# The tail of a four-layer FFN kernel: three instruction orders, two pairs of PSUM banks, and the place of the last layer's third product

## The edit

On VectorE the quantisation of z moves ahead of the first maximum of the Gelu chunks, and the addition of the third product goes from chunk 0 to chunk 2. On ScalarE the rounding of z (`tq`, `qz`) goes behind the first silu chunk. On TensorE the turn of `z2T` and `xcol` for the next tile goes into the second product of the pass before. The odd chunks of gate and up use `bh[0]` and `bh[1]`. The third product stands between chunks 1 and 2 of gate and up instead of ahead of them.

```diff
@@ -638,10 +638,10 @@
                         at_least(v, s_qh, 2 * i)
                     hk = hh[:, k * D:(k + 1) * D]
                     v.scalar_tensor_tensor(hk, bh[k % 2][:, :], sb2[:, 4:5], b1b[:, k * D:(k + 1) * D], ALU.mult, ALU.add).then_inc(s_hv, 1)
+                    if k == 1 and "A" in stages:
+                        quantise_z()
                     if k:
                         gelu_max(k - 1)
-                    if k == 2 and "A" in stages:
-                        quantise_z()
 
                 gelu_max(HC - 1)
                 v.wait_ge(s_hm, HC * i + HC)
@@ -655,7 +655,7 @@
                         at_least(v, s_i8, 2 * d)
                     v.wait_ge(s_sl3, HC * d + k + 1)
                     v.wait_ge(s_up, HC * d + k + 1)
-                    v.tensor_tensor(it[:, k * D:(k + 1) * D], sl[k % 2][:, :], bu[:, :], ALU.mult).then_inc(s_gv, 1)
+                    v.tensor_tensor(it[:, k * D:(k + 1) * D], sl[k % 2][:, :], (bu, bh[1])[k % 2][:, :], ALU.mult).then_inc(s_gv, 1)
                 if "C" in stages and k == 0:
                     v.wait_ge(s_sg3, c + 1)
                     v.wait_ge(s_t5, c + 1)
@@ -667,7 +667,7 @@
                     at_least(v, s_mz, c)
                     own_c(v.tensor_scalar(bz[2][:, :], bz[1][:, :], TINY, 16.0, ALU.max, ALU.mult))
                     v.reciprocal(bz[3][:, :], bz[2][:, :]).then_inc(s_bz, 1)
-                if "E" in stages and k == 0:
+                if "E" in stages and k == 2:
                     v.wait_ge(s_op3, e + 1)
                     v.tensor_tensor(tile_x(e), chan(bo), tile_x(e), ALU.add).then_inc(s_yo, 1)
                 if "C" in stages and k == 2:
@@ -744,19 +744,19 @@
                     act.wait_ge(s_hv, HC * i + k + 1)
                     hk = hh[:, k * D:(k + 1) * D]
                     act.activation(hk, hk, ACT.Gelu).then_inc(s_ge, 1)
-            if "A" in stages:
-                act.wait_ge(s_ca, CA * a + 3)
-                act.activation(tq[:, :], bz_t[:, :], ACT.Identity, bias=magic[:, 0:1], scale=stA[1 - slot][:, 2:3]).then_inc(s_mg, 1)
-                act.wait_ge(s_mg, a + 2)
-                at_least(act, s_t3, a)
-                act.activation(qz[:, :], tq[:, :], ACT.Identity, bias=magic[:, 1:2]).then_inc(s_qz, 1)
             if "D" in stages:
                 act.activation(warm[:, 1:2], magic[:, 0:1], ACT.Silu)
             for k in range(HC):
                 if "D" in stages:
                     act.wait_ge(s_gp, HC * d + k + 1)
                     at_least(act, s_gv, HC * d + k - 1)
-                    act.activation(sl[k % 2][:, :], bg[:, :], ACT.Silu).then_inc(s_sl3, 1)
+                    act.activation(sl[k % 2][:, :], (bg, bh[0])[k % 2][:, :], ACT.Silu).then_inc(s_sl3, 1)
+                if "A" in stages and k == 0:
+                    act.wait_ge(s_ca, CA * a + 3)
+                    act.activation(tq[:, :], bz_t[:, :], ACT.Identity, bias=magic[:, 0:1], scale=stA[1 - slot][:, 2:3]).then_inc(s_mg, 1)
+                    act.wait_ge(s_mg, a + 2)
+                    at_least(act, s_t3, a)
+                    act.activation(qz[:, :], tq[:, :], ACT.Identity, bias=magic[:, 1:2]).then_inc(s_qz, 1)
                 if "B" in stages and k < 2:
                     part = slice(k * HH, (k + 1) * HH)
                     act.wait_ge(s_hs, i + 1)
@@ -825,19 +825,25 @@
 
         def body(t, slot, stages):
             a, i, c, d, e = t + 1, t, t - 1, t - 2, t - 3
-            if "A" in stages:
-                pe.wait_ge(s_z2, a + 1)
+            def turn_mixed(n):
+                pe.wait_ge(s_z2, n + 1)
                 turn(lambda k: z2T[:, k, :], C, bz_t, ident, s_t1)
-                pe.wait_ge(s_xc, a + 1)
-                at_least(pe, s_xk, a)
-                at_least(pe, s_z3, c)
+                pe.wait_ge(s_xc, n + 1)
+                at_least(pe, s_xk, n)
+                at_least(pe, s_z3, n - 2)
                 turn(lambda k: xcol[:, k, :], C, bx, ident, s_t2)
+
+            more = "A" in stages and not (isinstance(a, int) and a == NT - 1)
+            if isinstance(t, int) and t == -1:
+                turn_mixed(0)
             for k in range(HC):
                 if "B" in stages:
                     if k == 0:
                         pe.wait_ge(s_e3, i + 1)
                         pe.wait_ge(s_wT, 16)
                     at_least(pe, s_hv, HC * i + k - 1)
+                    if "E" in stages and k < 2:
+                        at_least(pe, (s_sl3, s_gv)[k], HC * e + 4)
                     for q in range(C):
                         mm = pe.matmul(bh[k % 2][:, :], qzT[:, q, :], w1T[:, q, k * D:(k + 1) * D], start=(q == 0), stop=(q == C - 1))
                     mm.then_inc(s_hp, 1)
@@ -848,7 +854,7 @@
                         pe.wait_ge(s_z3, c)
                     pe.wait_ge(s_zst[1 - slot], ZST0 + 8 * (c - (1 - slot)) + 16)
                     turn(lambda n: r3[1 - slot][:, n, :], C, bx, ident, s_t5)
-            if "E" in stages:
+            def third_product():
                 pe.wait_ge(s_wT, 16 * 5)
                 pe.wait_ge(s_x2, min(t, NT) if isinstance(t, int) else t)
                 for q in range(F // P):
@@ -856,18 +862,27 @@
                         pe.wait_ge((s_t8, s_e8)[q // HT], 16 * e + 16)
                     mm = pe.matmul(bo[:, :], ibT[:, q, :], dT[:, q, :], start=(q == 0), stop=(q == F // P - 1))
                 mm.then_inc(s_op3, 1)
+
+            if "E" in stages and "D" not in stages:
+                third_product()
             if "D" in stages:
                 pe.wait_ge(s_e6, d + 1)
                 pe.wait_ge(s_wT, 16 * 4)
                 for k in range(HC):
-                    at_least(pe, s_sl3, HC * d + k)
+                    at_least(pe, s_sl3, HC * d + k - 1)
+                    if "B" in stages and k % 2:
+                        at_least(pe, s_hv, HC * i + 3)
                     for q in range(C):
-                        mm = pe.matmul(bg[:, :], mzT[:, q, :], gT[:, q, k * D:(k + 1) * D], start=(q == 0), stop=(q == C - 1))
+                        mm = pe.matmul((bg, bh[0])[k % 2][:, :], mzT[:, q, :], gT[:, q, k * D:(k + 1) * D], start=(q == 0), stop=(q == C - 1))
                     mm.then_inc(s_gp, 1)
-                    at_least(pe, s_gv, HC * d + k)
+                    at_least(pe, s_gv, HC * d + k - 1)
+                    if "B" in stages and k % 2:
+                        at_least(pe, s_hv, HC * i + 4)
                     for q in range(C):
-                        mm = pe.matmul(bu[:, :], mzT[:, q, :], uT[:, q, k * D:(k + 1) * D], start=(q == 0), stop=(q == C - 1))
+                        mm = pe.matmul((bu, bh[1])[k % 2][:, :], mzT[:, q, :], uT[:, q, k * D:(k + 1) * D], start=(q == 0), stop=(q == C - 1))
                     mm.then_inc(s_up, 1)
+                    if k == 1 and "E" in stages:
+                        third_product()
             if "A" in stages:
                 pe.wait_ge(s_qz, a + 1)
                 turn(lambda k: qz[:, k * P:(k + 1) * P], C, bf(bq), identb, s_t3)
@@ -888,8 +903,13 @@
                 for q in range(F // P):
                     if q % HT == 0:
                         pe.wait_ge(s_e4, 2 * i + q // HT + 1)
+                    if q == HT + 1 and more:
+                        turn_mixed(a + 1)
                     mm = pe.matmul(bo[:, :], qhT[:, q, :], w2T[:, q, :], start=(q == 0), stop=(q == F // P - 1))
                 mm.then_inc(s_op2, 1)
+            elif more:
+                pe.wait_ge(s_e3, a + 1)
+                turn_mixed(a + 1)
 
         passes(pe, body)
```

## The computation

```python
# L2: hidden 2048
h = gelu(bitlinear(x, w1, b1))        # activations rounded to int8 steps by row, weights to -1, 0, 1
x = x + bitlinear(h, w2, b2)
# L3: hidden 2048, blocks of 32 values share an exponent
gate = mx_linear(x, w_gate)
up = mx_linear(x, w_up)
x = x + mx_linear(silu(gate) * up, w_down)
```

## Baseline

| what | value |
|---|---|
| time, median of 3 runs | 2269.73 us (2268.09 to 2272.58) |
| the profiled execution's own time | 2272.49 us |
| its span | 2270.8 us |
| busy over the span: PE, DVE, ACT, POOL | 78%, 73%, 50%, 28% |
| three tile periods of the tail, 2008.09 to 2090.60 us | 82.51 us |
| in them, mean busy of one: PE, DVE, ACT, POOL | 21.94, 21.57, 20.19, 7.96 us |
| granted clock in them | 1.00, 0.94, 0.94 |

### Profiler output for the unedited kernel

How to read it: one execution, slowest core, us unless ns; L and a number is a source line. 1 busy time by engine, 2 the same in 40 slices (tenths; PEclk the granted TensorE clock), 3 DMA queues, 4 the chain that set the end, 5 groups by cost and what they waited for, 6 DMA issues and landing times.

```text
span 2270.8 us, 26133 instructions
## 1 busy us (share of the span) xinstructions
PE 1779.2 (78%) x7332; PEld 1161.0 (51%) x7332; DVE 1659.6 (73%) x2800; ACT 1127.5 (50%) x1756; POOL 629.2 (28%) x447
## 2 busy tenths in 40 slices
PE   2121999987999999996969898888886477778875
PEld 1111887764444444444757776776674233333331
DVE  7798796886889999996554467676665367777774
ACT  6788212102777777774421142434212577777760
POOL 0211322484444444444412010010000023322322
PEclk9555999998999999998989899999997699999997
DMA  5633221124898777847110112221422611111111
GB/s 167 240 121 106 71 84 33 29 29 121 250 283 230 205 190 191 226 104 249 66 42 0 45 58 91 72 83 59 128 72 63 143 29 47 46 46 46 45 39 33
DMA packets 245755, 237.47 MB, mean 105 GB/s; under 512 B 98143, under 2 KB 173550, under 8 KB 245504
## 3 DMA queue, kind: packets, MB, share of 16 engines
q1 hardware_dynamic: 225616, 202.28, 29.5%
q0 software_dynamic: 20016, 33.73, 7.7%
HBM read 250.82 MB, written 73.73 MB: 143 GB/s over the span
## 4 chain that ended last, share of the span: by engine, by line
PE 34%; DVE 27%; issue 11%; DMA 11%; ACT 10%; POOL 3%; SPq 3%; ACTq 0%; DVEq 0%; POOLq 0%
PE bank L2207 10%; PE bank L2098 5%; PE bank L2222 4%; POOL slots L1964 2%; DMA wt<-in_L_ffn_w_dram 2%; PE bank L2112 2%; PE bank L891 2%; PE bank L865 2%; PE bank L869 2%; PE bank L2203 1%; DVE nf L1180 1%; PE bank L2134 1%; DMA zg<-zrow,slot_token 1%; DVE XT L1300 1%; DVE wv L1319 1%
## 5 line engine op out<-in xcount | busy, mean ns | idle before, releaser
L2207 PE MATMUL bank<-ring_all,zTs 128*128 x640 | 291.2, 598 | 5.9 <-issue 5.6
L2002 POOL DMA_INDIRECT acc<-oe,slot_token x80 | 139.9, 1749 | 229.6 <-ACT oe L1782 223.1
L2207 PEld LDWEIGHTS bank<-ring_all,zTs 128*128 128x128 f32 x640 | 116.0, 191 | 125.9 <-issue 125.7
L2222 PE MATMUL bank<-ring_all,hTs 128*128 x320 | 151.4, 595 | 2.0 <-DVE hTs L1483 1.9
L2280 PE MATMUL bank<-W1h,Zh 128*128 128x512 f32 x256 | 104.3, 407 | 26.9 <-DVE cwb L1568 15.1
L2280 PE MATMUL bank<-W0h,Zh 128*128 128x512 f32 x256 | 105.6, 412 | 20.3 <-DVE cwb L1568 10.6
L2055 PE MATMUL bank<-ident,sg 128*128 128x128 f32 x64 | 17.7, 433 | 118.8 <-DVE sg L1259 118.7
L2280 PE MATMUL bank<-W0l,Zh 128*128 128x512 f32 x256 | 103.5, 404 | 0.0
L2280 PE MATMUL bank<-W0h,Zl 128*128 128x512 f32 x256 | 103.4, 404 | 0.0
L865 PE MATMUL bank<-gT,mzT 128*128 128x512 bf16 x256 | 72.1, 407 | 39.9 <-ACT sl L759 39.9
L2280 PE MATMUL bank<-W1l,Zh 128*128 128x512 f32 x256 | 102.5, 400 | 0.0
(11 more groups left out here) (402 smaller groups left out, 5180.3 us busy)
## 6 DMA issues: line engine op xcount, KB each, us to landing
ring_all<-in_L_ffn_we_dram SPq DMA_DIRECT2D x240, 512.0 KB
wt<-in_L_ffn_w_dram SPq DMA_DIRECT2D x64, 256.0 KB
ratios<-ro SPq DMA_DIRECT2D x48, 256.0 KB, 3.1
acc<-zero SPq DMA_DIRECT2D x2, 4096.0 KB, 18.6
back<-acc SPq DMA_DIRECT2D x32, 256.0 KB
r<-ratios SPq DMA_DIRECT2D x32, 256.0 KB, 3.3
raw<-in_L_ffn_ws_dram SPq DMA_DIRECT2D x24, 256.0 KB, 3.3
ek<-fek SPq DMA_DIRECT2D x18, 256.0 KB, 3.8
```

The source lines that it names most:

```text
L2002: g.indirect_dma_start(out=accs[t % 2], out_offset=bass.IndirectOffsetOnAxis(ap=slot_token[:, t:t + 1], axis=0), in_=oe[t % 3][:, :], in_o ...
L2207: mm = pe.matmul(hbk[1][t % 2][:, :], zTs[t % 2][:, c, :], weights(c), start=(c == 0), stop=(c == C - 1))
L2222: mm = pe.matmul(obk[1 + t % 2][:, :], hTs[t % 2][:, m, :], weights(C + m), start=(m == 0), stop=(m == 1))
```

## On the chip

New time over old: 0.9732, so faster.

The changed kernel takes 2209.55 us (median, 2207.96 to 2212.07), the kernel before, beside it, 2270.93 us. The ratio is 0.9732, with a 95% interval of 0.9715 to 0.9749: 61 us less.

What follows compares the result with a forecast made beforehand. A tail chain hopping between VectorE and ScalarE, no engine full, 28.1 us per tile. Net 2.5 us over 15 periods gives 37; 2269.7 - 37 - 7 = 2226, plus 2 for new waits: 2228 us, range 2212 to 2246.

Steps and rivals of the forecast that it cites:

- the quantisation of z belongs into VectorE's wait for the first Gelu: Tail loop: z quantisation moved into VectorE's 1.91 us wait brings the last Gelu forward by about 1.3 us per tile.
- tq and qz leave the way to the Silu load: Tail loop, ScalarE: rounding of z leaves the chain, saving 1.5 us, but delays ScalarE and products 1.5 us behind first silu.
- The second banks pay for that delay: Gate and up chunks: second banks remove the 1.40 us gate wait and most of the 0.86 us up wait, offsetting 1.5 us.
- The booked +0.3 us: Tail loop: net cost per tile left after the rounding's return behind the first silu and the second banks' gain, called about even.
- The turn inside the second product: Turn of z2T and xcol inside the w2 product: delays that product some 1.2 us, but VectorE reaches L706 later; counted nothing.
- The end, 7 us: Program end: two of four chunk pairs run during the third product's wait for transposed input, in two bodies; 7 us saved.
- The strongest way to the slower side: Tail loop: third product and turn push TensorE onto the loop, each tile losing about 1 us: 2285 us; slower 0.03.
- the 2 us kept for new waits: Whole kernel: allowance of 2 us added to the sum of 2226, giving 2228 us.

## Looking back

### Why the prediction was right in direction and too small

The main cause: the three new orders (the quantisation of z, its rounding tq and qz, the turn of z2T and xcol) take away most of what VectorE waits for in the tail's full passes. A pass is the time from one L706, the addition of the second product, to the next. VectorE works 21.5 us of it before and after; its waits at the Gelu maxima, the silu products and L706 fell from 5.04 to 1.74 us, and the pass from 27.68 to 24.24 us. The three orders alone, with one bank each for gate and up and the third product in its old place, leave 2.40 us of these waits and give a pass of 24.64 us in ten passes (24.96 over all 14 from the second L706 to the last) and 2234.3 us in all. That is 37 of the 61 us. VectorE is the busiest engine of the new pass, ahead of TensorE with 20.9 and ScalarE with 20.1 us; that its work is what now sets the pass is read from the traces, as no run took work off it.

Point by point:

- **A chain through VectorE and ScalarE sets the pass, and the quantisation of z belongs into VectorE's wait for the first Gelu: right.** 1.3 us were forecast; the wait at the Gelu maxima fell by 18.1/9 - 5.7/10 = 1.44 us a pass, to which the turn belongs too. With the quantisation alone put back, a pass is 1.46 us longer and the kernel takes 2236.2 us.
- **tq and qz leave the way to the Silu load (1.5 us) but come back with 1.5 us behind the first silu: the second half was the wrong step.** It delayed the products by what ScalarE does more, and did not ask what VectorE does in that time. Between the first and the second product VectorE has z3 and its block scales to do, in one pass of the changed kernel from 2024.22 to 2026.33 us. tq and qz lie in parallel with that; VectorE's wait there is 0.32 us. Together with the banks they were booked as 1.5 - 0.3 = 1.2 us a pass; VectorE's wait at the silu products fell by 27.3/9 - 9.5/10 = 2.08 us. With tq and qz alone put back a pass is 1.8 us longer (26.04 us) and the kernel takes 2236.8 us; 1.13 us of that is the wait for silu, 0.91 us a wait for the second product ahead of L706.
- **The second banks pay for that delay, by 1.40 + most of 0.86 us: wrong as booked.** The booked +0.3 us does not follow from these terms either: 1.5 less 1.40 and most of 0.86 is below zero. And there was nothing to pay for. ScalarE's wait of 1.40 us for the gate product was filled by tq and qz themselves (with the orders alone 0.23 us are left of it in the pass at 2035 us); of VectorE's waits the banks take the one for the up chunk. Laid on the orders, with the third product still in its old place, they take a pass from 24.64 to 23.89 us in ten passes, from 24.96 to 24.09 over all 14.
- **The turn inside the second product costs and brings nothing: wrong.** It was looked at for what it delays, the second product, and not for what it lets start. ScalarE's sigmoid and copies wait for it, and behind them the sigmoid, table load and first Gelu of the loop. With the turn alone at the head of the pass again, a pass of the traced run is 1.35 us longer (about 1 us where the second product ahead of it is not slow), and the kernel takes 2225.9 us. In return L706 now waits for the second product in some passes, 0.22 us on average.
- **The end, 7 us: the mechanism was right and the size was off.** The time from the last L706 to the end of the span fell by 13.6 us, from 63.5 to 49.9. About 10 us belong to the third product's place (60.1 us with it put back), some 3 us to the second banks (62.7 us with the orders alone, 60.1 with orders and banks), most likely because the gate chunks then need not wait for silu; that part was left out.
- **The strongest way to the slower side, TensorE pushed onto the loop by the third product and the turn: present, but small.** With the third product put back ahead of the gate chunks a pass took 23.89 us against 24.24 in ten passes, but all 14 passes together took the same time, 337.3 against 337.7 us. Without the orders TensorE matters more: banks and third product alone gave passes of 28.46 us, 0.8 us longer than before, and 2264.9 us in all.

In the sum, 37 us for the passes should have been 49, and 7 for the end 14; the 2 us kept for new waits were not needed.

The parts do not add. The orders alone bring 37 us and the banks with the third product alone 7 us, together 61. In the trace of the latter the second product ran late, and the turn behind it made ScalarE wait 4.06 us in the pass looked at; with the turn inside the product, ScalarE no longer waits for that product's end. That this is the whole of the interaction was not tried by itself.

### What to carry to other kernels

Write down for the engine with the most work in a loop what it does and where it waits. Book a moved instruction by what that engine waits more for it, so look at what it is doing at that moment before booking a delay. Ask of each move also what it lets start, not just what it holds up. The order of products can be worth much at the drain of a pipeline, where waits are long (10 us here), and next to nothing in its full passes; read both stretches apart, and look at every pass before taking a mean over some of them.

### What the runs showed of the hardware

VectorE's rounding L698, twice a pass with the same shape, takes 0.69 us, or 2.15 us beside a GpSimd instruction. Timeline of the changed kernel:

```profile
2033.06 1.22 DVE L690 TENSOR_TENSOR it<-it,bi 128x1024 f32<-128x1024 f32 x1
2033.10 2.95 POOL L810 TENSOR_TENSOR it<-it,bi 128x1024 f32<-128x1024 f32 x1 [1.72 <-DVE bi L688]
...
2034.45 2.15 DVE L698 TENSOR_SCALAR i<-it 128x1024 fp8e4<-128x1024 f32 x1 [0.17 <-DVE it L690]
...
2037.99 0.69 DVE L698 TENSOR_SCALAR i<-it 128x1024 fp8e4<-128x1024 f32 x1
```

The long one lies beside GpSimd's L810 and ends 0.55 us behind it. The Trainium skill, page "SBUF — State Buffer", section "SBUF: two separate sides", says that VectorE and GpSimd share one pair of ports as an exclusive lock: a VectorE instruction in a 2-port mode, or with two SBUF inputs against a GpSimd one that reads SBUF, and a GpSimd instruction exclude each other, and whichever starts first keeps the pair for its whole instruction. These rows agree: L690, with two inputs, starts 0.04 us ahead of L810, and L698 ends about one short L698 behind L810's end at 2036.05. In which mode L698 runs the trace does not show, and no run here moved L810 away. Over ten passes the mean of all L698 is 1.38 us, so a long one stands in every pass, 2.15 - 0.69 = 1.46 us of VectorE's 21.5.

TensorE's granted clock fell inside some passes, behind its wait for mzb, the quantised input of L3's products. The changed kernel in the pass at 2014 to 2038 us; windows first (us, busy of PE, PEld, DVE, ACT, POOL, granted clock):

```profile
2029.10:2031.40 2.30, 0.05 (x1) 0.00 (x0) 2.27 (x5) 2.18 (x4) 1.05 (x1) 1.00 0.15 43
2031.40:2033.70 2.30, 2.27 (x20) 1.90 (x20) 2.16 (x5) 1.44 (x2) 0.60 (x1) 0.53 0.25 71
```

The turns of mzb and qh there and in the pass at 2056 us, timeline, and last the turn of mzb in the kernel before:

```profile
2031.43 0.54 PE L823 MATMUL bank<-identb,mzb 128*128 128x128 bf16 x4 [2.29 <-POOL mzb L807]
2031.76 2.00 PE L823 MATMUL bank<-identb,qh 128*128 128x128 bf16 x16
...
2056.01 0.40 PE L823 MATMUL bank<-identb,mzb 128*128 128x128 bf16 x4 [2.29 <-POOL mzb L807]
2056.25 0.61 PE L823 MATMUL bank<-identb,qh 128*128 128x128 bf16 x8
```

```profile
2008.54 0.40 PE L823 MATMUL bank<-identb,mzb 128*128 128x128 bf16 x4 [0.33 <-POOL mzb L807]
```

After a wait of 2.29 us the clock went down towards its lower level, 1.2 of 2.4 GHz, in the one pass (0.53 granted) and stayed up in the other (1.00), with the same wait. The wait is new: TensorE waited 0.33 us at this place before the change, and 0.33 us too with the orders alone, whose ten passes have a granted clock of 1.00. With the second banks added, the third product still in its old place, it waited 2.06 to 2.13 us, and the granted clock was 0.96: the chunks of gate and up are done earlier, and TensorE waits for mzb instead. With tq and qz alone put back that wait was 2.77 us in the pass looked at, the granted clock over ten passes 0.91 (0.98 in the changed kernel), and L706 waited 1.13 us a pass for the second product. That makes a later, slower second product the likely reason why that kernel took 2236.8 us where 2224 to 2230 were expected; the clock itself was not tried.
